# Scores of the first attention as three passes over split operands, split by GpSimd

## The edit

The folded keys and the normalised, transposed x are each split by GpSimd into a high part, rounded to the format fp32r, and the rest in the same format. For tiles 2 to 15 a score is then the sum of three products of one pass (high x high, high x rest, rest x high) in place of one full float32 product. The transposes of the next block's x move from ahead of tile 2 of a block to ahead of tile 1, and GpSimd's splits stand in its queue between its other work. The split parts lie in memory that the first loads of two expert weights (`nat1`, `nat2`) used, so those loads move behind the last scores. The list of buffers and semaphores is left out here.

```diff
             for a, n in zip(w1h, ("L1_xattn_Wq", "L1_xattn_Wk", "L1_xattn_Wv", "L2_xattn_Wq", "L2_xattn_Wk",
                                   "L2_xattn_Wv", "L2_xattn_Wfc")):
                 load(as3(a), rows(I[n]), in_c)
-            load(nat1.rearrange("p (e n) -> p e n", e=2 * NE), rows(I["L1_ffn_w1"].rearrange("e h d -> (e h) d")), in_c)
-            load(nat2.rearrange("p (e n) -> p e n", e=2 * NE), rows(I["L1_ffn_w2"].rearrange("e h d -> (e h) d")), in_c)
...
+            sp.wait_ge(sh_taken, start_of("sh", 1))
+            load(nat1.rearrange("p (e n) -> p e n", e=2 * NE), rows(I["L1_ffn_w1"].rearrange("e h d -> (e h) d")), in_c)
+            load(nat2.rearrange("p (e n) -> p e n", e=2 * NE), rows(I["L1_ffn_w2"].rearrange("e h d -> (e h) d")), in_c)
...
-            for b in range(NB):
-                block_rstd(b, b)
+            def split_keys(b):
+
+                pool.wait_ge(sh_full, SCORES0 + 2 if b < 2 else FOLDED0)
+                for k in range(KD):
+                    q = slice(b * 1024, (b + 1) * 1024)
+                    full = keysA[:, k * 4096 + b * 1024:k * 4096 + (b + 1) * 1024]
+                    pool.tensor_copy(key_hi[k][:, q], full)
+                    pool.drain()
+                    ins = pool.tensor_tensor(key_lo[k][:, q], full, key_hi[k][:, q].bitcast(F32), ALU.subtract)
+                ins.then_inc(keys_split, 1)
+
+            def split_x(b):
+
+                if b == 0:
+                    pool.wait_ge(pt_moved, 8)
+                    pool.wait_ge(sh_full, SCORES0 + 2)
+                else:
+                    pool.wait_ge(pt_moved, Block(b - 1).fill("pt", 0, 3)[0] + 1)
+                par = (Block(b).fill("ln", 0)[1] + 1) % 2
+                pool.tensor_copy(xhi[par], xnT[:, par])
+                pool.drain()
+                pool.tensor_tensor(xlo[:, par], xnT[:, par], xhi[par].bitcast(F32), ALU.subtract).then_inc(x_split, 1)
+
+            block_rstd(0, 0)
+            block_rstd(1, 1)
+            split_keys(0)
+            split_x(0)
+            block_rstd(2, 2)
+            split_keys(1)
+            block_rstd(3, 3)
+            split_x(1)
+            split_keys(2)
+            split_keys(3)
...
                 for c in after[b]:
+                    if c in (4, 10):
+                        split_x(2 if c == 4 else 3)
                     if c < 2 * NFQ:
...
             def scores16(stage, u, j):
                 n, slot = score_fill(stage, u, j)
                 sh_slot(n)
+                if stage == 0 and 4 * u + j >= 2:
+                    pe.wait_ge(keys_split, u + 1)
+                    pe.wait_ge(x_split, u + 1)
+                    par, t = (Block(u).fill("ln", 0)[1] + 1) % 2, slice(j * P, (j + 1) * P)
+                    for c in range(2):
+                        q = slice(u * 1024 + c * 512, u * 1024 + (c + 1) * 512)
+                        lhs = [m for k in range(KD) for m in (xhi[par][:, k, t], xhi[par][:, k, t], xlo[:, par, k, t])]
+                        rhs = [m for k in range(KD) for m in (key_hi[k][:, q], key_lo[k][:, q], key_hi[k][:, q])]
+                        mm = product(sh[slot][:, c * 512:(c + 1) * 512], lhs, rhs)
+                        if c == 0:
+                            mm.then_inc(scored_half, 1)
+                    mm.then_inc(sh_full, 1)
+                    return
...
-                        elif j == 2 and b.u + 1 < NB:
-                            norm_T(stage, b, 4)
+                        elif j == 1 and b.u + 1 < NB:
+                            norm_T(stage, b, 2)
...
-                                wait_T(stage, b.u + 1, 5)
+                                wait_T(stage, b.u + 1, 3)
...
-                        if j == 1 and b.u + 1 < NB:
-                            norm_move(0, b, 4)
+                        if j == 0 and b.u + 1 < NB:
+                            norm_move(0, b, 2)
...
                         if i == 0:
-                            norm_next(0, straight[0], xn_free(0, straight[0], 5))
+                            norm_next(0, straight[0], xn_free(0, straight[0], 3))
                         if j == 3 and b.u + 2 < NB:
-                            norm_next(0, straight[b.u + 1], xn_free(0, straight[b.u + 1], 5))
+                            norm_next(0, straight[b.u + 1], xn_free(0, straight[b.u + 1], 3))
```

More of the change, by code:

```diff
@@ L110, in layers_kernel @@
         xn = sb("xn", [P, TB * D])
-        xnT = sb("xnT", [P, 2, KD, S])
         ctxT = sb("ctxT", [P, KD, NC_])
@@ L115, in layers_kernel @@
         work = sb("work", [P, 4096])
-        with nc.sbuf_tensor("area1", [P, 16384], F32) as area1, nc.sbuf_tensor("area2", [P, 12288], F32) as area2, \
+        with nc.sbuf_tensor("xnT", [P, 2, KD, S], F32) as xnT, nc.sbuf_tensor("area1", [P, 16384], F32) as area1, nc.sbuf_tensor("area2", [P, 12288], F32) as area2, \
                 nc.sbuf_tensor("area3", [P, 9216], F32) as area3:
             pass
+        xlo = sb("xlo", [P, 2, KD, S], F32R)
         wA = sb("wA", [P, 2, 4096], F32R)
@@ L128, in layers_kernel @@
         sB = sb("sB", [P, 2, 512], F32R)
-        sb("pad2", [P, 512 + 4096])
+        sb("pad2", [P, 512])
+        kh = sb("kh", [P, 4096], F32R)
         hidR = sb("hidR", [P, 2, 2, 2 * S], F32R)
@@ L206, in layers_kernel @@
         keysA = area1[:, 0:8192]
+        key_lo = [wA[:, k, :] for k in range(KD)]
+        key_hi = [kh[:, :], hidR[:, :, :, :].rearrange("p a b c -> p (a b c)")]
+        xhi = [wB[:, 1, 2816:3840].rearrange("p (k t) -> p k t", k=KD),
+               sC[:, :, :].rearrange("p a b -> p (a b)").rearrange("p (k t) -> p k t", k=KD)]
         valsO = area1[:, 8192:16384]
@@ L346, in layers_kernel @@
         gate_act = sem("gate_act")
+        keys_split, x_split = sem("keys_split"), sem("x_split")
         relu_ready = sem("relu_ready")
@@ L424, in prob_fill @@
             b, j = t // TB, t % TB
-            return Block(b).fill("pt", stage, half + (2 * j if j < 2 or b + 1 == NB else 2 * j + 2))[0]
+            return Block(b).fill("pt", stage, half + (2 * j if j < 1 or b + 1 == NB else 2 * j + 2))[0]
         ln7 = {name: start_of("ln", 6) + i for i, name in enumerate(
```

## The computation

```python
x = x + tanh(g_xattn[0]) * _L0_xattn_ref(_layernorm(x), ctx, ctx, mask, Wq, Wk, Wv, Wo, bo)

def _L0_xattn_ref(q, k, v, mask, Wq, Wk, Wv, Wo, bo):      # 16 heads of 64, context of 64 rows
    qh, kh, vh = heads_split(q @ Wq), heads_split(k @ Wk), heads_split(v @ Wv)
    dots = einsum('bhid,bhjd->bhij', qh, kh) * scale
    dots = where(mask[:, None, :, :], -finfo.max, dots)
    out = einsum('bhij,bhjd->bhid', softmax(dots), vh)
    return out.transpose(0, 2, 1, 3).reshape(b, n, h * d) @ Wo + bo
```

## Baseline

| | before |
|---|---|
| median of 3 runs | 893.89 us (892.46 to 899.9) |
| the profiled execution | 894.39 us |
| its span | 892.6 us |
| TensorE busy (PE) | 780.2 us, 87% |
| VectorE busy (DVE) | 578.2 us, 65% |
| ScalarE busy (ACT) | 412.6 us, 46% |
| GpSimd busy (POOL) | 278.3 us, 31% |

### One profiled run, no edit

How to read it: one execution, slowest core, us unless ns; L and a number is a source line. 1 busy time by engine, 2 the same in 40 slices (tenths; PEclk the granted TensorE clock), 3 DMA queues, 4 the chain that set the end, 5 groups by cost and what they waited for, 6 DMA issues and landing times.

```text
span 892.6 us, 13977 instructions
## 1 busy us (share of the span) xinstructions
PE 780.2 (87%) x4234; PEld 594.0 (67%) x4236; DVE 578.2 (65%) x1670; ACT 412.6 (46%) x1139; POOL 278.3 (31%) x280
## 2 busy tenths in 40 slices
PE   6789999985789787869998799979999988999996
PEld 5556667663256665559897677756676665599974
DVE  3566778657997674566663787775757466854424
ACT  2465887855643752224553554443233223244442
POOL 1000187070001448424445111252000433424540
PEclk9899999996989976889999999999999998999999
DMA  9606993000001002136434600021000111334318
GB/s 296 134 1 214 383 330 104 1 1 1 0 1 36 1 1 83 66 113 225 152 112 169 220 1 1 1 94 36 1 1 0 48 44 36 107 107 138 114 65 294
DMA packets 55478, 83.34 MB, mean 93 GB/s; under 512 B 14688, under 2 KB 44384, under 8 KB 55136
## 3 DMA queue, kind: packets, MB, share of 16 engines
q1 hardware_dynamic: 48496, 63.52, 22.6%
q0 software_dynamic: 6912, 18.95, 5.9%
HBM read 61.41 MB, written 37.95 MB: 111 GB/s over the span
## 4 chain that ended last, share of the span: by engine, by line
PE 56%; DVE 12%; ACT 8%; issue 8%; DMA 5%; another core or an unknown queue 5%; DVEq 3%; POOL 2%; SPq 1%; ACTq 0%; POOLq 0%
PE sh L743 18%; PE ob L743 14%; PE pt L711 7%; PE ob L1155 4%; PE sh L1155 3%; PE pt L743 2%; DMA work<-xg 2%; POOL xg L630 2%; DVE stats L1797 2%; PE ob L1296 2%; PE pt L1147 1%; DMA area<-yt 1%; DVE x L2244 1%; PE sh L805 1%
## 5 line engine op out<-in xcount | busy, mean ns | idle before, releaser
L743 PE MATMUL sh<-area,xnT 128*128 128x512 f32 (+1 forms) x384 | 134.2, 497 | 1.6 <-ACT area L1742 1.0
L743 PE MATMUL ob<-area,work 128*128 128x256 f32 x512 | 116.0, 379 | 3.7 <-ACT work L1365 3.7
L743 PEld LDWEIGHTS ob<-area,work 128*128 128x128 f32 x512 | 96.8, 190 | 28.4 <-issue 14.5
L639 POOL DMA_INDIRECT yt<-xn,work x80 | 76.8, 960 | 114.7 <-ACT xn L1653 93.8
L575 POOL TENSOR_TENSOR rstd<-var,minush 128x4 f32<-128x4 f32 (+1 forms) x29 | 31.2, 1076 | 258.4 <-DVE var L1804 258.4
L743 PEld LDWEIGHTS sh<-area,xnT 128*128 128x128 f32 x384 | 62.8, 195 | 51.7 <-issue 49.0
L1388 ACT ACTIVATE work<-work,mx 128x64 f32<-128x64 f32 x256 | 85.1, 335 | 23.4 <-DVE mx L1934 23.4
L630 POOL DMA_INDIRECT xg<-area,dest x64 | 65.4, 1021 | 63.4 <-DVE dest L2222 46.0
L711 PE MATMUL pt<-ident,work 128*128 128x128 f32 (+1 forms) x292 | 41.5, 282 | 19.7 <-issue 7.3
L743 PE MATMUL ob<-area 128*128 128x256 f32 (+1 forms) x152 | 43.9, 448 | 14.6 <-DVE x L1854 7.2
L711 PEld LDWEIGHTS pt<-ident,work 128*128 128x128 f32 (+1 forms) x292 | 33.8, 142 | 27.0 <-issue 21.9
(11 more groups left out here) (314 smaller groups left out, 1705.4 us busy)
## 6 DMA issues: line engine op xcount, KB each, us to landing
work<-xg SPq DMA_DIRECT2D x80, 129.0 KB, 2.2
area<-in_L_ffn_w SPq DMA_DIRECT2D x4, 2048.0 KB, 10.1
area<-yt SPq DMA_DIRECT2D x8, 1024.0 KB, 8.6
area<-in_L_xattn_Wq SPq DMA_DIRECT2D x2, 1024.0 KB, 9.6
x<-in_x SPq DMA_DIRECT2D x1, 2048.0 KB, 14.9
area<-in_L_xattn_Wo SPq DMA_DIRECT2D x2, 1024.0 KB, 15.6
area<-in_L_xattn_Wkv SPq DMA_DIRECT2D x2, 1024.0 KB
out<-x SPq DMA_DIRECT2D x4, 512.0 KB, 3.7
```

What stands on the lines that cost most here:

```text
L639: pool.indirect_dma_start(yt[:, :], bass.IndirectOffsetOnAxis(ap=back_to[:, 2 * i + q:2 * i + q + 1], axis=0), ypair[i % 2][:, q * D:(q + ...
L743: mm = pe.matmul(o, a, b, start=(k == 0), stop=(k == len(lhs) - 1))
```

## Measured

Slower: a run takes 0.55% more time than it did.

The changed kernel takes 899.76 us (median), the kernel before 894.68 us beside it: a ratio of 1.0055, 95% interval [1.0036, 1.0073], about 5 us slower. The forecast was 3 us faster.

A forecast was written before the change was run, and what follows sets the result against it. The prediction took TensorE to set the pace in the first attention. Scores 10 us cheaper, less new waits of 3 and 4 us, gave 3 us gained: 891 us, range 883 to 900 us.

The forecast's parts named there:

- The scores of a tile fall from 3.44 to between 2.6 and 2.9 us, 10 us in all: First attention, 14 score tiles: 12 one-pass products of 512 columns each make the stage 8 to 12 us shorter, say 10.
- TensorE waits about 3 us for the x of block 1: First attention: tile 1 begins near 80.5 us, but VectorE only starts writing that x at 82.56 us; about 3 us lost.
- TensorE waits about 4 us for the split of block 2's x: First attention: GpSimd's split ends near 126 us, TensorE wants it near 122 us; about 4 us lost.
- ScalarE and VectorE have room beside TensorE: First attention: TensorE sets the pace, its transposes, scores and values running one after the other with no wait between.
- The key splits should just be in time: GpSimd's splits of the folded keys, 8 to 11 us a block, should just be ready when needed; no loss counted.
- The strongest other side that the prediction named: GpSimd's splits beside busy VectorE: 6 us a pair, queue 11 us later, TensorE waits some 15 us; 902 us.

## Looking back

### Why the prediction was wrong

The prediction said 891 us, 3 us faster; the kernel became about 5 us slower (899.76 against 894.68 us, ratio 1.0055). That is inside the stated range and on the wrong side.

- *The scores of a tile fall from 3.44 to between 2.6 and 2.9 us, 10 us in all.* Right: 2.77 us, 9.4 us in all.
- *TensorE waits about 3 us for the x of block 1, since its transposes moved ahead of tile 1.* Right: 2.8 us.
- *TensorE waits about 4 us for the split of block 2's x, which stands behind four weight conversions.* Right in kind, 2.5 us: the split's subtraction took 2.35 us and its copy 1.04 us, but the conversions began at 110.75 us in place of 106.56 us, so it ended at 129.4 us and not near 126. TensorE wanted it at 127.0 us and not near 122; its tile took 7.09 us, where the prediction had a little under 7. With both waits mended, the attention fell from 125.6 to 122.4 us.
- *ScalarE and VectorE have room beside TensorE.* Not quite: TensorE waited another 1.6 us for two normalisings, which took 2.98 and 2.37 us beside GpSimd's splits in place of 1.23 us, and 0.7 us for ScalarE's moves. The 1.6 us are read from the trace; no run took away these two splits alone. With all four waits, 7.6 us, and some smaller pieces, the attention came out at 125.6 us against 125.4 us before: the whole gain was spent inside it.
- *The key splits should just be in time.* This is the step that failed. They were in time, but that was the wrong question. It asked only whether TensorE would wait for GpSimd, and took GpSimd's work ahead of the attention to be free. In those 20 us it ran beside VectorE, which was on the path: five of VectorE's instructions, with all their tensors in SBUF, waited for GpSimd's (the normalising of tile 0 3.04 us in place of 1.23 us, an 8-column copy 1.28 us in place of 0.17 us), 4.4 us in all. TensorE's waits for VectorE there grew from 2.80 to 7.13 us, and the folding of the values took 23.86 us in place of 19.56 us.

That is the main cause of the measured outcome: GpSimd's splits hold up VectorE in the folding of the values, 4.3 us (and by the trace another 1.6 us inside the attention), while what the three-pass scores save is spent on waits that the change itself made. The runs show it from both sides. In the three profiled kernels with GpSimd's work beside the folding it took 23.85 or 23.86 us; in the five without, 19.56 us at a granted clock of 1.00 from 50 to 62 us, and 20.85 to 20.99 us at 0.86. GpSimd's work alone, added to the kernel before with full float32 scores, gave the same folding of 23.86 us and a ratio of 1.0052. With no split ahead of the attention, the folding was back at 19.56 us. With the same work begun some 30 us later, behind the writing of block 1's x, the attention took exactly its time before and the ratio was 1.0014 [0.9979, 1.0050]. That interval overlaps with the one of the work beside the folding [1.0022, 1.0082]: that the place decides is shown by the traces, and the times agree with it. With the splits gone from the folding and both waits mended, the ratio was 0.9983 [0.9953, 1.0012].

The strongest other side that the prediction named, splits of 6 us a pair and 15 us of waiting for block 2's x, was not what happened: a pair took about 3.4 to 4.6 us and the wait was 2.5 us. It had the two engines side by side, but put a price only on GpSimd's delay and none on VectorE's. The time, 899.76 us, came out near its 902 us for another reason.

The Trainium skill has the rule that the prediction lacked. Its page "SBUF — State Buffer", section "Who interferes with whom", says that VectorE and GpSimd share one pair of SBUF ports, as a lock that is held for a whole instruction; that a VectorE instruction with two SBUF inputs, or a copy or tensor_scalar in a mode that uses both ports, contends with GpSimd; and that one with at most one SBUF input outside those modes does not. The traces here agree: the two-input normalising (1.23 to 3.04 us), the tensor_scalar on SBUF (0.75 to 1.37 us) and the copy (0.17 to 1.28 us) were held up, the tensor_scalar that reads PSUM stayed at 0.74 us and the statistics, with one input in SBUF, at 1.41 us.

What stays open: how much of the 9.4 us a better order could keep. The one that was tried kept 2.4 us in the trace, and the times could not tell that from zero.

### What to carry to other kernels

Work given to an idle GpSimd is not free where VectorE is on the path: look up which VectorE instructions of that stretch have two inputs in SBUF, or copy or scale from SBUF to SBUF, as those were held up here, and put GpSimd's work beside others (PSUM reads, statistics) or where VectorE has slack. When a stage bound by one engine gets cheaper on it, list who must deliver within the shorter tile, in which place of its queue, before the gain is counted. To judge a change of half a per cent, measure the stretch that it touches in the trace: here the spans of two executions differed by 10 us, the stretches by 4.4 us, the medians by 5 us.

### What the runs showed of the hardware

- A delay by GpSimd can be many times the delayed instruction. Four VectorE instructions of together 1.37 us took 6.28 us beside GpSimd's copies and subtractions, and an 8-column copy went from 0.17 to 1.28 us. GpSimd pays too: its copy of 1,024 columns took 1.04 us or 2.03 us.
- A wait of TensorE can cost more than itself, but need not. Behind a wait of 2.5 us for a split, the changed kernel ran its 12 score products in 2.97 us at a granted clock of 1.00, and the variant with block 0 in float32 in 4.50 us. Busy time and granted clock of that stretch in the changed kernel and, below it, in the variant (us; TensorE, its weight loads, VectorE, ScalarE and GpSimd busy; clock, DMA share, GB/s):

```profile
120.00:130.00 10.00, 7.25 (x36) 5.84 (x35) 6.66 (x9) 8.68 (x45) 9.14 (x8) 1.00 0.95 315
120.00:130.00 10.00, 7.28 (x31) 6.06 (x32) 5.36 (x8) 6.47 (x35) 9.12 (x8) 0.85 0.72 233
```

TensorE was busy for 7.25 and 7.28 us of it; why the clock fell in one alone stays open.

- A one-pass fp32r product of 512 columns took 0.23 us, a full float32 one two instructions of 0.43 us: three passes cost 0.69 us against 0.86 us.
